# Adding the causal mask on VectorE, in the instruction that takes the row maximum

## The diff under test

The products with the mask are taken out of the diagonal maxima tiles. The mask becomes a float32 tile of 512 columns that holds the causal square in its last 128 columns and zeros elsewhere. On a diagonal tile, VectorE adds the tail of this mask, as wide as the scores, to the bank, writes the masked scores to a new SBUF buffer, and takes the maximum over them, in one call; a semaphore that nobody waits for is incremented just ahead of it. Tiles off the diagonal keep the plain maximum, and the second computation of the scores keeps its mask products.

```diff
-        m["mask_qk"] = sb("mask_qk", [P, P], BF16)
+        m["mask_qk"] = sb("mask_qk", [P, CH])
+        m["masked_scores"] = sb("masked_scores", [P, RING, CH])
...
-        nc.gpsimd.affine_select(out=m["mask_qk"][:], in_=m["mask_qk"][:], compare_op=ALU.is_ge, fill=MASKED,
+        last = m["mask_qk"][:, CH - P:CH]
+        nc.gpsimd.affine_select(out=last, in_=last, compare_op=ALU.is_ge, fill=MASKED,
                                 base=0, pattern=[[-1, P]], channel_multiplier=1).then_inc(squares_set, 1)
...
                 pe.wait_ge(ring_read, r + 1)
-                diagonal = causal and (qb + 1) * P == ck * CH + w
                 for c in range(0, P, VW):
                     q = qb % QPC * P + c
                     mm = nc.tensor.matmul(ring[bank][c:c + VW, 0:w], qs[0:MROW, slot, qb // QPC, j, q:q + VW],
-                                          ks[0:MROW, slot, j, ck * CH:ck * CH + w], start=True, stop=not diagonal)
-                for c in range(0, P, VW) if diagonal else ():
-                    mm = nc.tensor.matmul(ring[bank][c:c + VW, w - P:w], m["identb"][:, c:c + VW], m["mask_qk"][:],
-                                          start=False, stop=True)
+                                          ks[0:MROW, slot, j, ck * CH:ck * CH + w], start=True, stop=True)
                 mm.then_inc(ring_ready, 1)
...
                 dve.wait_ge(ring_ready, r + 1)
-                nc.vector.tensor_reduce(maxima[:, slot, qb // QPC, QPC * j + qb % QPC, ck:ck + 1], ring[bank][:, 0:w], X,
-                                        ALU.max).then_inc(ring_read, 1)
+                to = maxima[:, slot, qb // QPC, QPC * j + qb % QPC, ck:ck + 1]
+                if causal and (qb + 1) * P == ck * CH + w:
+                    dve.sem_inc(on_diagonal, 1)
+                    nc.vector.tensor_tensor_reduce(out=m["masked_scores"][:, bank, 0:w], in0=ring[bank][:, 0:w],
+                                                   in1=m["mask_qk"][:, CH - w:CH], scale=1.0, scalar=-3e38,
+                                                   op0=ALU.add, op1=ALU.max, accum_out=to).then_inc(ring_read, 1)
+                else:
+                    nc.vector.tensor_reduce(to, ring[bank][:, 0:w], X, ALU.max).then_inc(ring_read, 1)
```

More of the change, by code:

```diff
@@ L563, in attention @@
     sums_ready, m_split, primed, zero_set = (s(n) for n in ("sums_ready", "m_split", "maxima_primed", "zero_set"))
+    on_diagonal = s("on_diagonal")
     STACK_IN, M_IN = 16 * 2 * PARTS, 16 * PARTS
```

## The program it belongs to

```python
# query: (2, 1024, 128), 16 heads of 8
q, k = apply_rope(q, sin, cos), apply_rope(k, sin, cos)
scores = jnp.einsum('bhqd,bhkd->bhqk', q, k) / jnp.sqrt(jnp.float32(dh))
causal = jnp.triu(jnp.ones((T, T), dtype=bool), k=1)
scores = jnp.where(causal[None, None], jnp.float32(-1000000000.0), scores)
attn = jax.nn.softmax(scores, axis=-1)
out = jnp.einsum('bhqk,bhkd->bhqd', attn, v)
...
```

## Baseline

| | before |
|---|---|
| time, median of 3 | 867.64 us |
| the profiled execution, time | 867.7 us |
| its span | 865.9 us |
| TensorE products busy | 748.1 us (86%) |
| VectorE busy | 649.2 us (75%) |
| ScalarE busy | 471.1 us (54%) |
| GpSimd busy | 190.6 us (22%) |
| all maxima reductions of both attentions | 512.8 us, 896 of them |
| all mask products of the maxima tiles | 60.8 us, 1024 of them |

### Its profile

How to read it: one execution, slowest core, us unless ns; L and a number is a source line. 1 busy time by engine, 2 the same in 40 slices (tenths; PEclk the granted TensorE clock), 3 DMA queues, 4 the chain that set the end, 5 groups by cost and what they waited for, 6 DMA issues and landing times. The chain is left out here.

```text
span 865.9 us, 27305 instructions
## 1 busy us (share of the span) xinstructions
PE 748.1 (86%) x11870; PEld 379.0 (44%) x11871; DVE 649.2 (75%) x1364; ACT 471.1 (54%) x588; POOL 190.6 (22%) x338
## 2 busy tenths in 40 slices
PE   4829999999999985579999999999999999850895
PEld 2412555555555433312444444444444443450884
DVE  4939888888888507469999999999999993160464
ACT  1310556666665772400777777777777779610442
POOL 7210211121121104400111111111111111056486
PEclk9955999999999997855999999999999999965898
DMA  4251210210220000540101010101001003352221
GB/s 113 73 141 44 59 31 33 59 48 21 53 59 4 4 9 3 128 128 2 39 20 35 26 34 25 34 27 34 26 23 37 2 4 92 85 161 97 81 82 30
DMA packets 29492, 43.34 MB, mean 50 GB/s; under 512 B 6775, under 2 KB 22280, under 8 KB 28224
## 3 DMA queue, kind: packets, MB, share of 16 engines
q1 hardware_dynamic: 27168, 37.21, 15.9%
q0 software_dynamic: 1600, 3.36, 1.1%
q10 hardware_dynamic: 608, 1.07, 0.5%
HBM read 28.74 MB, written 12.93 MB: 48 GB/s over the span
## 5 line engine op out<-in xcount | busy, mean ns | idle before, releaser
L885 DVE TENSOR_REDUCE a_maxima<-mx 128x1 f32<-128x512 f32 (+3 forms) x896 | 512.8, 627 | 67.2 <-PE mx L738 37.7
L868 ACT ACTIVATE a_probs<-st 128x1024 f32<-128x1024 f32 x448 | 394.9, 933 | 246.8 <-PE st L750 153.0
L735 PE MATMUL mx<-ks,qs 96*32 96x512 bf16 (+3 forms) x3584 | 330.0, 385 | 31.9 <-issue 17.1
L750 PE MATMUL st<-qs,ks 128*32 128x512 bf16 (+3 forms) x3584 | 259.9, 359 | 3.2 <-ACT a_probs L868 2.7
L768 PE MATMUL po<-a_probs,vst 128*32 128x512 f32 (+3 forms) x1792 | 212.0, 547 | 0.7 <-ACT a_probs L868 0.6
L735 PEld LDWEIGHTS mx<-ks,qs 96*32 96x32 bf16 x3584 | 100.2, 97 | 209.8 <-DVE a_maxima L885 97.8
L750 PEld LDWEIGHTS st<-qs,ks 128*32 128x32 bf16 x3584 | 96.0, 97 | 80.1 <-ACT a_probs L868 22.2
L692 POOL TENSOR_TENSOR a_mparts<-a_mrows,a_zeros 16x128 bf16<-16x128 f32 x32 | 14.3, 447 | 523.5 <-DVEq L901 523.5
L768 PEld LDWEIGHTS po<-a_probs,vst 128*32 128x32 f32 x1792 | 53.7, 111 | 38.0 <-ACT a_probs L868 2.1
L738 PE MATMUL mx<-mask_qk,identb 128*32 128x128 bf16 x1024 | 60.8, 235 | 0.0
L753 PE MATMUL st<-mask_kq,identb 128*32 128x128 bf16 x1024 | 52.9, 220 | 0.0
(11 more groups left out here) (159 smaller groups left out, 536.1 us busy)
## 6 DMA issues: line engine op xcount, KB each, us to landing
qs<-parts_q SPq DMA_DIRECT2D x48, 192.0 KB
ks<-parts_k SPq DMA_DIRECT2D x48, 192.0 KB
w<-in_L_ffn_w SPq DMA_DIRECT2D x8, 512.0 KB, 8.1
parts_q<-a_probs SPq DMA_DIRECT2D x12, 256.0 KB, 4.5
parts_k<-a_probs SPq DMA_DIRECT2D x12, 256.0 KB, 4.7
slots<-no_token SPq DMA_DIRECT2D x1, 2955.5 KB, 14.0
moe_taken<-slots SPq DMA_DIRECT2D x23, 128.5 KB, 2.1
qs<-a_mparts SPq DMA_DIRECT2D x96, 4.0 KB, 1.7
```

The costliest lines, as they stand in the source:

```text
L735: mm = nc.tensor.matmul(ring[bank][c:c + VW, 0:w], qs[0:MROW, slot, qb // QPC, j, q:q + VW], ks[0:MROW, slot, j, ck * CH:ck * CH + w], sta ...
L750: mm = nc.tensor.matmul(st[pair][c:c + VW, jj, 0:w], ks[:, slot, j, kb * P + c:kb * P + c + VW], qs[:, slot, qc, j, q0:CH], start=True, st ...
L868: nc.scalar.activation(probs[:, (2 * h + pair) % PROBS, :, 0:w], st[pair][:, :, 0:w], ACT.Exp).then_inc(exp_done, 1)
L885: nc.vector.tensor_reduce(maxima[:, slot, qb // QPC, QPC * j + qb % QPC, ck:ck + 1], ring[bank][:, 0:w], X, ALU.max).then_inc(ring_read, 1)
```

## Measured

About level: a run takes 0.25% less time than it did.

The changed kernel takes 865.87 us (median of 20 runs, 864.75 to 868.45) against 868.05 us of the kernel before in the same comparison. The ratio is 0.9975, with a 95% interval of 0.9966 to 0.9984: a gain of 2.2 us, a quarter of a per cent. The profiled execution has a span of 864.0 us.

A forecast was written before the change was run, and what follows sets the result against it. TensorE narrowly bounds 92 to 296 us; its gain of at most 12 us is roughly used up by waits at 0.09 us a tile, and at 0.15 the stretch grows about 10 us. Forecast 871 us, range 858 to 886.

The forecast's parts named there:

- That TensorE bounds the stretch and that a mask group costs about 0.06 us, 12 us at most: From 92 to 296 us, TensorE is busy 201.5 of 204 us; removing 210 mask groups gains at most about 12 us.
- That streaming two inputs costs the same as one: On VectorE's 512 columns, a two-input operation takes 674 ns and a plain maximum 687, so streaming was expected to cost the same.
- That the second result and the semaphore step keep VectorE busy for 0.06 to 0.15 us more a tile: On queued diagonal tiles, both add 0.06 to 0.15 us; at 0.09 us, 210 tiles add 19 us, VectorE at 194 of 204.
- The prediction's sum at 0.15 us a tile: From 92 to 296 us, VectorE would need 206 us and the stretch would grow by about 10 us.
- That the gain is used up by new waits between the engines: With three banks between the engines, new waits for VectorE roughly use up TensorE's 12 us at 0.09 us a tile.
- That the opening at half clock is neutral: In the opening, at half clock, the change was expected to be about neutral.
- The way to the other side that the prediction named: Second result costs next to nothing, VectorE stays at 175 us, most of the 12 us come back: 858 us.

## Afterwards

### Why the prediction was wrong

The forecast was 871 us, slower by 3; the measured time is 865.87 us, faster by 2.2 (ratio 0.9975, 0.9966 to 0.9984). It lies in the stated range of 858 to 886 us, on the other side of no change.

**The main cause of the outcome.** The change is two changes that nearly cancel. Taking the mask products off TensorE is worth 9.8 us: with them left out and a plain maximum on every tile, the kernel took 858.17 us instead of 867.93. What VectorE got in their place costs 7.1 us: with the new instruction and the mask products both, it took 875.07 us. Most of that loss is not the instruction but the semaphore increment ahead of it, which makes VectorE start late on a tile that it has been waiting for. Without the increment, the changed kernel took 861.28 us, 4.6 us less; with the increment and a plain maximum, no mask anywhere in the maxima, it took 864.08 us, 5.9 us more than without. Each of these differences is good to about 2 us.

**That TensorE bounds the stretch and that a mask group costs about 0.06 us, 12 us at most: held.** A mask group is the four mask products of one diagonal tile. The 210 groups of the stretch from 92 to 296 us were read as 12 us from the distance between starts in the timeline, not as their 46.9 us of busy time. All 256 groups of the kernel turned out to be worth 9.8 us, or 0.038 us each. Where the rest of the 0.06 us went, no run shows; waits that TensorE has in any case are a likely place.

**That streaming two inputs costs the same as one: held.** On 512 columns the new instruction takes 690 ns, the plain maximum 687.

**That the second result and the semaphore step keep VectorE busy for 0.06 to 0.15 us more a tile: this step failed.** The prediction took the price of a small instruction, 0.19 us, as that of one that runs alone, put about half of it on each diagonal tile, and got a VectorE that is busy for 194 of 204 us. Measured, VectorE is busy for 176.1 us, 1.2 more than before. The read-out of the maximum does take 83 ns, but it lies over the neighbouring instructions, and the next tile starts 0.61 us after a 512-column tile where it was 0.60. The new instruction costs about 0.01 us a tile, some 3 us in all (861.28 less 858.17, with the filling of the wider mask in it). The trace before already had the sign: the small instruction of 0.19 us starts at 184.37 us, and the maximum behind it only 0.10 us later:

```profile
184.47 1.81 DVE L885 TENSOR_REDUCE a_maxima<-mx 128x1 f32<-128x512 f32 x4
```

The prediction's sum at 0.15 us a tile doesn't come out either: a VectorE that needs 206 us in a stretch of 204 lengthens it by 2 us, and the other 8 of the 10 us were put there without a row.

**That the gain is used up by new waits between the engines: it came out in the main, for another reason, and so by luck.** VectorE is not too busy; it starts late. With the increment ahead, the wait for the products sits in the increment, and the operation behind it starts only after that. Of the diagonal tiles for which VectorE stood idle, the median one started 0.05 us after its last product before the change, 0.20 us after it with the change, 0.16 us with the increment and a plain maximum, and 0.05 us with the new instruction and no increment. The prediction priced the increment as occupancy, where it is latency, paid when VectorE is ahead of TensorE and hidden when tiles queue. TensorE's weight loads do wait longer for banks, 37.4 us against 22.9 in the stretch, but most of that is no loss: without the increment they still wait 31.9 us, in a kernel that is 6.7 us faster than before.

The Trainium skill's page "Perfetto Trace Analysis" describes such a difference in its sections "Sequencer-only Instruction (DRAIN, etc)" and "DVE / Act Engine Instruction (TENSOR_ADD, Activation, etc)": an instruction of the engine is already decoded and in a wait queue while it waits, whereas one that the sequencer handles alone holds up the decoding of the next until it is done. The four starts of 0.05, 0.20, 0.16 and 0.05 us agree with that, and so do the increments in the trace: they start 0.05 us after the last product, and the operation follows 0.15 us (new instruction) or 0.11 us (plain maximum) behind them; how the extra time splits between decoding and the rest, no run here shows.

**That the opening at half clock is neutral: not quite.** The opening is the part before the first exponential; from 60 to 89.6 us the granted clock in it was 0.50. That exponential starts at 89.62 us before and at 90.67 us after; without the increment it starts at 89.53 us, though the first maximum starts 0.8 us later there too than before. About one microsecond of the loss may lie in the opening. Single profiles don't settle it.

**The way to the other side that the prediction named, 858 us with a second result that costs next to nothing: right about VectorE, not about the time.** VectorE stayed at 176.1 us, near the 175 named there. The increment kept the kernel from it; without the increment it took 861.28 us.

### What to carry to other kernels

In this kernel a wait with an instruction of its own ahead of the work cost nothing that shows in a full queue (0.598 us from tile to tile with and without it) and 0.1 to 0.15 us each time the engine stood idle for it. So on two engines that hand buffers back and forth it belongs in the instruction that needs the data. The price of an extra instruction should be read from the distance between starts in a queue, with its own duration as a bound, and separately from the lag behind the producer where the consumer waits. When a change takes work from one engine and adds some to another, running each half alone tells in two runs what the sum hides: here 9.8 us gained and 7.1 us lost.

### What was not expected of the hardware

The read-out of the accumulator shows 83 ns and starts 0.07 us before the main instruction's shown end (at 122.58 us, where the main one runs from 121.97 for 0.68 us), at the same time as the next main instruction. And one semaphore increment that nobody waits for, placed ahead of 256 tiles, made 4.6 us with the new instruction behind it, and 5.9 us with a plain maximum, where up to 0.9 us may be the filling of the wider mask.
